# Gated attention layer: the sum of squares by two rounded products in place of one fp32 product

### What is the reference?

```python
H, KVH, D, CHUNK = (32, 8, 128, 128)
y = (y_intra + y_inter).reshape(B, H, L, D).transpose(0, 2, 1, 3)
rms = jnp.sqrt(jnp.mean(jnp.square(y), axis=-1, keepdims=True) + RMS_EPS)
y = y / rms * gnorm_w
gate = (hidden_states @ Wg.T).reshape(B, L, H, D)
y = y * (gate * jax.nn.sigmoid(gate))
return y.reshape(B, L, H * D) @ Wo.T
```

### What was edited?

ScalarE squares each bank twice, once into a rounded tile `sqh` and once into the fp32 tile `lsq`. VectorE subtracts the first from the second and rounds the rest into `sql`, for both banks, ahead of the gate multiplies of `scaled`. TensorE sums `sqh` and `sql` by two fp32r products with a rounded matrix of ones for each bank, and waits for the new semaphore `ql` in place of `sq`.

```diff
+        with nc.sbuf_tensor("squares", [P, 2048], F32R) as squares_t:
+            squares = squares_t[:, :]
...
+        sqh, sql, onesr = squares[:, 0:1024], squares[:, 1024:2048], mrow[:, 0:P]
...
+            E.link(pool.tensor_copy(onesr, ones))
...
                         E.need("py", 2)
                         for c in range(TT):
+                            act.activation(sqh[:, c * 512:(c + 1) * 512], PS[:, 6 + c, :], ACT.Square)
                             E.sig(act.activation(lsq[:, c * 512:(c + 1) * 512], PS[:, 6 + c, :], ACT.Square), "sq")
...
                     E.need("gt", 2)
                     for c in range(TT):
+                        at = slice(c * 512, (c + 1) * 512)
                         E.need("sq", c + 1)
+                        E.sig(dve.tensor_tensor(sql[:, at], lsq[:, at], f32(sqh[:, at]), ALU.subtract), "ql")
+                    for c in range(TT):
                         z = lsg[:, c * 512:(c + 1) * 512]
                         E.sig(dve.scalar_tensor_tensor(z, PS[:, 6 + c, :], gcol, z, ALU.mult, ALU.mult), "zz")
...
                     for c in range(TT):
-                        E.need("sq", c + 1)
-                        E.sig(pe.matmul(PS[:, 3 + c, :], ones, lsq[:, c * 512:(c + 1) * 512], start=True, stop=True), "pss")
+                        at = slice(c * 512, (c + 1) * 512)
+                        E.need("ql", c + 1)
+                        E.sig(product(PS[:, 3 + c, :], [(onesr, sqh[:, at]), (onesr, sql[:, at])]), "pss")
```

More of the change, by code:

```diff
@@ L89, in _incs @@
     for n, k in (("pq", 1), ("pk", 1), ("pg", 1), ("rq", 1), ("rk", 1), ("dex", 2), ("dsel", 1), ("ps", 3), ("mm", 3),
-                 ("py", 2), ("ge", 2), ("gl", 1), ("ge1", 1), ("gt", 2), ("sq", 2), ("pss", 2), ("lnb", 2), ("rs", 2), ("zz", 2), ("ff", 2),
+                 ("py", 2), ("ge", 2), ("gl", 1), ("ge1", 1), ("gt", 2), ("sq", 2), ("ql", 2), ("pss", 2), ("lnb", 2), ("rs", 2), ("zz", 2), ("ff", 2),
                  ("fh", 2), ("fl", 2)):
```

### What does the profiler show before the change?

The page is one execution under the profiler, slowest core; times in us unless marked ns, Lnnn a source line. Parts: engine busy times, 40 slices in busy tenths (PEclk is TensorE's granted clock), DMA queues, the critical chain, the costliest instruction groups (busy, mean ns, idle before and its releaser), DMA issues.

```text
span 2207.4 us, 34391 instructions
## 1 busy us (share of the span) xinstructions
PE 1971.7 (89%) x13302; PEld 1566.2 (71%) x13302; DVE 1299.3 (59%) x2615; ACT 1029.8 (47%) x1835; POOL 713.8 (32%) x979
## 2 busy tenths in 40 slices
PE   4678998884999999999999999878899979899997
PEld 3656765774787788778877887666677747777765
DVE  5776673446566666666666666554666624766643
ACT  2324443441455655665566555633455534344442
POOL 5899980671122222222222222156000225000001
PEclk9878997895999999999999999989999979899998
DMA  2100000100111111211111111012000111000001
GB/s 90 44 1 2 2 2 2 60 29 15 32 49 58 49 58 49 58 48 58 48 58 56 53 46 59 18 39 67 1 2 2 35 34 39 1 2 2 2 1 39
DMA packets 45666, 72.29 MB, mean 33 GB/s; under 512 B 4768, under 2 KB 14112, under 8 KB 45504
## 3 DMA queue, kind: packets, MB, share of 16 engines
q1 hardware_dynamic: 34480, 51.65, 7.4%
q10 hardware_dynamic: 10544, 17.83, 2.9%
q0 software_dynamic: 480, 0.60, 0.1%
HBM read 67.44 MB, written 2.23 MB: 32 GB/s over the span
## 4 chain that ended last, share of the span: by engine, by line
PE 68%; DVE 13%; issue 5%; ACT 4%; POOL 4%; DMA 3%; ACTq 1%; SPq 0%; DVEq 0%; POOLq 0%
PE PS L1631 41%; PE PS L1860 4%; PE PS L1981 4%; PE PS L1842 3%; PE PS L1750 2%; PE PS L1824 2%; ACT fa L962 2%; PE PS L1806 2%; PE PS L1918 2%; ACTq L1015 1%; PE PS L1989 1%; PE PS L1992 1%; PE PS L1990 1%; PE PS L1647 1%; PE PS L1772 1%
## 5 line engine op out<-in xcount | busy, mean ns | idle before, releaser
L1631 PE MATMUL PS<-wC,xT 128*128 128x256 f32 (+2 forms) x1776 | 305.2, 327 | 7.6 <-DVE xT L1391 4.5
L962 ACT ACTIVATE fa<-PS 128x384 f32<-128x384 f32 (+1 forms) x384 | 181.4, 527 | 250.5 <-PE PS L1827 248.6
L1631 PEld LDWEIGHTS PS<-wC,xT 128*128 128x128 f32 x1776 | 260.1, 199 | 34.1 <-issue 10.3
L1295 DVE TENSOR_REDUCE small<-PS 128x3 f32<-128x384 f32 (+1 forms) x384 | 213.3, 598 | 103.5 <-PE PS L1806 99.3
L1631 PE MATMUL PS<-wC 128*128 128x512 f32 x768 | 195.7, 411 | 7.8 <-POOL wC L807 7.8
L641 POOL CAST wC<-stage 128x512 fp32r<-128x512 f32 x97 | 63.4, 654 | 415.1 <-PE PS L1631 237.4
L1631 PEld LDWEIGHTS PS<-wC 128*128 128x128 f32 x768 | 146.2, 190 | 52.8 <-issue 23.4
L807 POOL TENSOR_TENSOR wC<-fa,wC 128x512 fp32r<-128x512 f32 x64 | 86.5, 1373 | 296.1 <-ACT wC L1080 296.1
L1631 PE MATMUL PS<-xT,wC 128*128 128x256 f32 x1152 | 151.0, 290 | 6.1 <-issue 4.2
L1631 PEld LDWEIGHTS PS<-xT,wC 128*128 128x128 f32 x1152 | 143.2, 194 | 13.9 <-issue 11.6
L1631 PE MATMUL PS<-rt,wC 128*128 128x256 f32 x1152 | 149.6, 288 | 0.0
(11 more groups left out here) (276 smaller groups left out, 3911.2 us busy)
## 6 DMA issues: line engine op xcount, KB each, us to landing
fa<-scratch_G ACTq DMA_DIRECT2D x66, 256.0 KB, 4.3
stage<-in_w_l1a_q SPq DMA_DIRECT2D x32, 256.0 KB, 3.3
stage<-in_w_l1a_g SPq DMA_DIRECT2D x32, 256.0 KB, 3.3
stage<-in_w_l1a_o SPq DMA_DIRECT2D x32, 256.0 KB, 2.9
stage<-in_w_l1a_kv SPq DMA_DIRECT2D x17, 256.0 KB, 3.1
stage<-in_w_l2a SPq DMA_DIRECT2D x12, 256.0 KB, 2.6
stage<-in_w_l3a SPq DMA_DIRECT2D x12, 256.0 KB, 2.8
x<-in_x SPq DMA_DIRECT2D x4, 512.0 KB, 9.4
```

Of the source, the lines that this page charges most:

```text
L962: E.sig(act.activation(V.pt[:, 2 * (i % 2) + j, 0:cols], PS[:, j, 0:cols], ACT.Exp, scale=c["scale"]), "pt")
L1295: E.sig(dve.tensor_reduce(nm[:, o_ % 2, 0:n, h:h + 1].rearrange("p t h -> p (t h)"), PS[:, 2 + j, 0:384 if c["causal"] else 512].rearrange ...
L1631: ins = pe.matmul(dst, a, b_, start=(i == 0), stop=(i == len(terms) - 1), skip_group_check=True)
```

### How fast was the old version?

| what | us | share or count |
|---|---|---|
| span of the profiled execution | 2207.4 | its own time 2209.2 |
| PE (TensorE matmul) busy | 1971.7 | 89% of the span |
| DVE (VectorE) busy | 1299.3 | 59% |
| ACT (ScalarE) busy | 1029.8 | 47% |
| POOL (GpSimd) busy | 713.8 | 32% |
| fp32r passes of 512 columns on wC (L1631) | 195.7 | 768 passes |
| fp32 passes of the sum of squares (L1918), in the window 600 to 1400 us | 54.4 | 116 passes |
| sum of squares, first and last start | 582.3 and 1428.6 | 32 steps |

### What was predicted before the run?

TensorE was taken to bound the gated layer, except where some scores wait for VectorE's rotation. Odd-group steps +24 us, even-group steps +10 and ten chunkless steps -8 gave +26 on 2209; forecast 2232 us, 2205 to 2245 in 8 of 10 cases.

### Did it help?

New time over old: 1.0343, so slower.

The kernel became slower: 2284.64 us (median of four runs, 2281.76 to 2287.55) against 2208.79 us, a ratio of 1.0343 with a 95% interval of 1.0326 to 1.0361. The forecast was 2232 us with a range of 2205 to 2245; the direction held, but the rise is 76 us and not 23.

A forecast was written before the change was run, and what follows sets the result against it.

The forecast's parts named there:

- The gain of the products: Gated layer, TensorE: four fp32 passes (1.88 us) become fp32r (about 1.0), gaining some 0.8 us a step, 25 us in 32.
- The later chain: VectorE's 21 chunk steps: rotation about 2.1 us later, costing 24 us into odd groups and 10 us into even ones.
- The DMA wait: VectorE's chain between two chunk splits: the wait for the next weight chunk's DMA, taken as 2.93 us.
- The reserve that was pointed to: VectorE's chain in chunk steps: some of it may be taken up by earlier landings; no size given.
- The strongest way to the other side: Gated layer: next chunk already staged or chain absorbed, every step keeps 0.8 us, 2184 us; faster by over 0.2%: 0.13.

### Why the prediction had the right sign and a third of the size

The main cause of the 76 us is the chain that VectorE runs in 21 of the 31 step changes between the squares and the rotation of the next queries: split one weight chunk, wait for the next to land in the freed slot, split it, rotate. The change starts that chain some 2 us later, and TensorE waits at its end. With the first chunk split moved ahead of the squares, into VectorE's idle time, and all of the change's work kept, the kernel took 2181.1 us in place of 2284.6, and the layer 27.3 us less than before the change in place of 83.1 more. The forecast had this chain, at 26 us, and the runs give it 24.7. What it failed on is what the later start brings with it: the weights land later (40.6 us of the layer, with the low clock that this brings) and TensorE runs at its lower clock behind the waits (another 17.8 us). The layer's 83.1 us can be put together from measured layers:

| part | from, to (layer, us) | us |
|---|---|---|
| the whole change, with the first chunk split taken off the chain | 847.3, 820.0 | -27.3 |
| the split put back behind the squares, without the two costs below | 820.0, 872.0 | +52.0 |
| TensorE at its lower clock behind the waits | 872.0, 889.8 | +17.8 |
| weight load issued behind the decay rows, with the low clock this brings | 889.8, 930.4 | +40.6 |

The first two parts sum to the 24.7 us; the +52.0 holds waits for VectorE that the kernel before had too. With the products alone changed the layer took 837.6 us, or some 832 without one stray step, so the products give some 10 to 15 us of it on the old chain, and ScalarE's and VectorE's added work takes 34 to 40. The last two parts depend on their order: the clock given back first, by passes of no use and with the late weights left as they were, was worth 28.5 us.

- **The gain of the products.** Forecast: 0.8 us a step, 25 us, kept in the ten steps without chunks. Those steps took 264.6 us in place of 272.4, 0.78 each. Right. With the products alone changed, and one square and no subtraction (its sums are twice too large), the kernel took 2194.8 us, 11 us less than before: the eleven chunk steps into odd groups were bound by VectorE already and gain nearly nothing.
- **The later chain.** Forecast: the rotation starts 2.1 us later, 2.2 us lost in each of eleven steps and 1.0 in each of ten, 26 us net. With the two further costs removed, those steps were 2.0 and 1.05 us longer than before, the layer 24.7 us longer, and the kernel took 2230.1 us. The size is right (the forecast's own working gives 2.1 us of delay and its sum uses 2.2), but it is only a third of the result. One place was not as forecast: in the first step of each odd group TensorE did not wait at the scores but ahead of them, at the gates product, 18.8 us in four steps, for a weight chunk that GpSimd splits. SyncE issues the loads of both stage slots in one order, so the load of GpSimd's chunk is issued right behind that of VectorE's, once VectorE has freed its slot; in one such step GpSimd had idled 14.26 us when its chunk landed. No run takes this path apart from the rest.
- **The DMA wait, the term that was mis-sized.** The sum took the next chunk's wait as the 2.93 us of one row of before and moved it along unchanged. It was 3.3 us on average before and grew to 4.7, 29.6 us over the 21 steps. Counted from the first square, ScalarE's issue of the next decay rows came 1.0 us later than before, through the two added squares, but VectorE's release of the stage slot 2.0 us later, through squares and subtractions; so two issues that had stood 0.76 us apart changed places, and the weights are now issued behind 512 KB of rows. With the rows loaded behind the norm, the waits fell from 97.9 to 68.1 us, the layer by 40.6 us, and the kernel took 2247.7 us, 37 us less. The Trainium skill, "DMA: Bandwidth & Descriptors", section "Issuing engines are not separate DMA queues", says that transfers started by different engines run on the same 16 DMA engines and interleave. The trace agrees: in one step of the changed kernel the weight loads on SyncE's queue landed 5.4 us behind their issue (median of two), with the rows issued 0.26 us ahead of them on ScalarE's queue; in the same step before it was 3.1 us, with the rows issued 0.76 us behind them.
- **The clock, a term that was missing.** The sum counted idle time only. Behind many of its idle stretches, though not behind all, TensorE ran at 1.2 GHz: six score passes took 5.49 us behind an idle time of 4.53 us, where they take 2.84 at 2.4 GHz, and the mean granted clock of the layer fell from 1.00 to 0.95. Compared with the kernel whose first chunk split was moved ahead of the squares, with a clock of 1.00, the same passes were busy 36.0 us longer (846.1 for 810.1). With 516 passes of no use put into the idle stretches the clock came back to 1.00, all other passes were busy 811.1 us, and the kernel took 2260.9 us, 24 us less with more work. The Trainium skill, "TensorE: Matmul & The Clock Gate", section "What's actually happening", describes the engine as throttled by default, with activity releasing the throttle to 2.4 GHz; the granted clock of the layer, 0.95 with its idle stretches and 1.00 with them filled, agrees.
- **The reserve that was pointed to.** The forecast thought the chain might be partly absorbed and so chose a range down to 2205 us and up to only 2245. Nothing absorbed it: 24.7 of the 26 us stood with both further costs removed. The risk lay on the other side, as a longer wait also slows the passes behind it: when the rows' load was moved and VectorE's waits fell by 29.8 us, TensorE's passes became 16.0 us shorter too.

The strongest way to the other side, that the next chunk is already staged and every step keeps its gain, at 2184 us, did not happen in this kernel, but its mechanism and its price hold where the chunk is staged early: the kernel with the first chunk split ahead of the squares took 2181.1 us.

### What carries over to other kernels?

Where an off-path engine is delayed, follow not only the wait behind it but every issue that it triggers, on a common time line with the issues of the other queues: two transfers that stand under 1 us apart can change places. And count new idle time of TensorE at more than its length, since the passes behind it can run at half the clock (here 36.0 us of longer passes beside 74.4 us of idle time, of the 110.4 us that the waits cost against the kernel without them). Ask also whether the delayed chain holds a piece that fits into idle time ahead of the delay: moving one 1.1 us split turned a loss of 76 us into a gain of 1.1%.

### What did the runs show of the hardware?

- Work of no use made a kernel faster: 516 added fp32r passes of 256 columns, 0.13 us each, in time that was idle, took 24 us off (2284.6 to 2260.9 us), the clock of the layer going from 0.95 to 1.00.
- The four fp32 passes of two products of 512 columns took 1.88 us and the four fp32r passes that took their place 1.10, and the steps that TensorE bounds gained 0.78 us each.
- ScalarE's four squares overlap in part: about 0.60 us each, they start 0.47 to 0.50 us apart.
